# Softmax reciprocals in a two-layer attention kernel: spread through a scratch in HBM instead of out of SBUF rows

## The chip, the cores and the metric

The kernel runs on all 8 cores of one Trainium2 chip. Each core works alone on its share of the images; nothing is exchanged between cores. The metric is the device time in microseconds of the slowest core. The profile is one execution, shown for its slowest core, core 2.

## The reference

Two layers of the same form follow each other, each with its own weights. `x` has the shape (4, 32, 32, 768); there are 12 heads of 64 channels.

```python
def layer(x, Wqkv, b, Wproj, bproj, rel_pos_h, rel_pos_w):   # b is absent in layer 0
    q, k, v = heads((x @ Wqkv) + b)                # each (B * 12, 1024, 64)
    rel_h = einsum('bhwc,hkc->bhwk', q_image, Rh)  # Rh, Rw: gathered relative positions
    rel_w = einsum('bhwc,wkc->bhwk', q_image, Rw)
    bias = rel_h[..., :, None] + rel_w[..., None, :]
    attn = softmax(scale * einsum('bqc,bkc->bqk', q, k) + bias)
    return merge(einsum('bqk,bkc->bqc', attn, v)) @ Wproj + bproj

x = x + layer(groupnorm(x), ...layer 0...)
x = x + layer(groupnorm(x), ...layer 1...)
```

## The kernel before, in words

Two cores share an image. Both compute layer 0 for all 1024 tokens; in layer 1 each computes the queries of its own 512 tokens. A layer has four stages: group norm, the products for q, k and v (float32 products made of three passes over a high and a low part, lines 648 to 650), attention, and the output projection.

Attention goes in passes. A pass is one pair of heads and 512 queries, so layer 0 has 12 passes and layer 1 has 6. A pass has 8 steps, one for each tile of 128 keys. In a step TensorE computes the scores of the keys against the 1024 columns (two heads of 512 queries) in two pairs of matmuls (lines 700 and 703), ScalarE takes the exponential into one of eight buffers `probs` (line 955), and TensorE multiplies these with the values (line 713). The scores and exponentials run two steps ahead of the values: in step u of ScalarE's list stands the exponential of step u + 2. The denominators are sums over the keys: GpSimd adds the even buffers (lines 1360 and 1363), VectorE the odd ones (lines 1135 and 1138), VectorE joins both (line 1143), and TensorE sums over the partitions with a matmul by ones (line 730). The row maxima for a later pass are computed beside this: a maximum tile on TensorE (line 681) into one PSUM buffer, and its reduction on VectorE (line 1119); each waits for the other.

The sums of a pass end as four groups of 32 equal rows: partitions 32 i to 32 i + 31 hold the sums of the quarter i, 256 wide (2 heads of 2 halves). In the next pass VectorE takes the reciprocals of them in step 2 (line 1159, tile `recip_quarters`, part of `spare`). They are needed as `recip`, a tile of 128 partitions by 512: the 64 channels of the first head and the 64 of the second, each with the reciprocals of its head in every partition. This spread is done by DMAs from one partition to 64, a quarter each (line 395): two from ScalarE's queue in step 3, behind its exponential, two from GpSimd's queue between its adds of steps 4 and 6. In step 7 VectorE multiplies the output of the pass, `taken`, by `recip` (line 1164), and in the next step ScalarE may overwrite `taken` with the next output (`take_out`). The last pass of a layer doesn't use the spread; it has its own reciprocals (line 1172). So the spread runs in 16 passes.

Each engine works through its list in the order written; the list of a step is the function `attention_step` of that engine. Waits on semaphores stand in the list, and an engine that waits runs nothing behind the wait. A DMA is issued by the engine in whose list it stands and runs beside it. SP issues the large loads of each pass (line 502, the query channels for ScalarE's copies into `ring`, among them). The row of maxima for the next pass goes by four small DMAs out of `rowf` (line 386), two by ScalarE in step 1 and two by GpSimd.

Of the kernel before, what the change touches and what calls it, by code (L numbers as in the profile page):

```python
# [5 lines left out]
F32 = mybir.dt.float32  # L6
# [5 lines left out]
P = 128  # L12
# [8 lines left out]
HALF = 512  # L21
# [64 lines left out]
ROWS_BY_POOL = range(2)  # L86
ROWS_BY_ACT = range(2, P // HW)
COPIES_AT = {7: (0, 1), 1: (2,)}
RECIPS_AT, SPREAD_AT, NORMALISE_AT = 2, 3, 7
SPREADS_BY_ACT = (0, 1)  # L90
SPREADS_BY_POOL = (2, 3)


def steps_before(l, n):
# [4 lines left out]
def recips_before(l, n):  # L99

    return (PASSES[0] - 1) * l + n
# [43 lines left out]
def after(engine, sem, value):  # L145

    if value > 0:
        engine.wait_ge(sem, value)


def two_layers(nc, x, wqkv, wproj, qk_bias, v_bias, proj_bias, by_row, by_col, code_max, code_score, member,
               result):
    with ExitStack() as ctx:
# [3 lines left out]
        def sem(name):  # L157
            return ctx.enter_context(nc.semaphore(name))

        k_dram = nc.dram_tensor("k_scratch", (PAIRS, P, 2, S), F32, kind="Internal").ap()  # L160
        q_dram = nc.dram_tensor("q_scratch", (PAIRS, HD, 2, HALVES[0], 2, HALF), F32, kind="Internal").ap()
        r_dram = nc.dram_tensor("r_scratch", (PAIRS, 2, HW, 2, HALVES[0], 2, HALF), F32, kind="Internal").ap()
        PART = {"q": (1, 0), "k": (0, 1), "r": (0, 1)}

        max_code_dram = nc.dram_tensor("max_code_scratch", (HD, S), F32, kind="Internal").ap()
# [155 lines left out]
        pv_done = sem("pv_done")  # L321
        out_taken = sem("out_taken")
        recips_ready = sem("recips_ready")
        recip_loaded_by_act = sem("recip_loaded_by_act")
        recip_loaded_by_pool = sem("recip_loaded_by_pool")
        last_recip = sem("last_recip")
        an_ready = sem("an_ready")
        ah_ready = sem("ah_ready")
# [44 lines left out]
        def load_row(engine, l, n, parts, loaded):  # L373
# [10 lines left out]
            for b in parts:  # L384
                rows = slice(b * HW, (b + 1) * HW)
                engine.dma_start(to[:, :, rows], rowf[rows, :].bitcast(F32)).then_inc(loaded[e], 16)

        def spread_recips(engine, l, n, quarters, loaded):

            engine.wait_ge(recips_ready, recips_before(l, n) + 1)  # L390
            after(engine, an_ready, PASSES[0] * l + n)
            for i in quarters:
                e, half = i // 2, i % 2
                rows = recip_quarters[i * HW:i * HW + 1, :].rearrange("o (r s) -> o r s", r=1)
                engine.dma_start(recip[own[e], half * QUARTER:(half + 1) * QUARTER],
                                 rows.to_broadcast([1, HD, QUARTER])).then_inc(loaded, 16)

        def wait_for_recips(engine, count):

            engine.wait_ge(recip_loaded_by_act, 16 * len(SPREADS_BY_ACT) * count)  # L400
            engine.wait_ge(recip_loaded_by_pool, 16 * len(SPREADS_BY_POOL) * count)

        def place_of(l, n):

# [532 lines left out]
        def _(act):  # L937
# [32 lines left out]
            def row_out(l, n):  # L970
# [4 lines left out]
                    wait_for_row(act, (rows - 1) // PASSES[0], (rows - 1) % PASSES[0])  # L975
                copy(rowf[:, :], turned[:, :]).then_inc(row_ready, 1)

            def copy_channels(l, n, i):

                first = SET * (n % 2)  # L980
                if i == 0:
                    act.wait_ge(channels_loaded, 16 * ((PASSES[0] - 2) * l + n - 1))
                copy(ring[:, first + i, :], ring[:, first + SET - 1, :].bitcast(F32)).then_inc(ring_copied, 1)
# [30 lines left out]
            def attention_step(l, n, u):  # L1014
                ahead, v = n + (u + AHEAD) // STEPS, (u + AHEAD) % STEPS
                if n > 0 and u == 0:
                    take_out(l, n - 1)
                if ahead < PASSES[l]:
                    exps(l, ahead, v)
                of = n + (1 if u < SET else 2)  # L1020
                if 1 < of < PASSES[l]:
                    for i in COPIES_AT.get(u, ()):
                        copy_channels(l, of, i)
                if u == LATE and n + 1 < PASSES[l]:
                    row_out(l, n + 1)

                    load_row(act, l, n + 1, ROWS_BY_ACT, row_loaded_by_act)
                if n > 0 and u == SPREAD_AT:
                    spread_recips(act, l, n - 1, SPREADS_BY_ACT, recip_loaded_by_act)
                if u == LATE - 1 and n + 1 < PASSES[l]:  # L1030
                    spread_max(l, n + 1)
                if n == PASSES[l] - 1:
                    if u in W_AT:

                        act.wait_ge(max_done, steps_before(l, PASSES[l]))
                        act.wait_ge(sc_done, steps_before(l, PASSES[l] - 1))
                        w_high(l, W_AT[u])
                    if u in ATTN_AT:
                        c = ATTN_AT[u]

                        act.wait_ge(sc_done, steps_before(l, PASSES[l] - 1) + (0, 0, 6, 8)[c])
                        act.wait_ge(an_ready, PASSES[0] * l + (c + 1) * HALVES[l])
                        attn_high(l, c)
                    if u == STEPS - 1:

                        act.wait_ge(pv_done, steps_before(l, PASSES[l] - 1) + 2)
                        act.wait_ge(added, added_before(l, PASSES[l] - 1) + 1)
                        act.wait_ge(added_even, 3 * (PASSES[0] * l + PASSES[l] - 1) + 1)
                        act.wait_ge(an_ready, PASSES[0] * l + 5 * HALVES[l])
                        attn_high(l, 4)  # L1050
# [65 lines left out]
        def _(dve):  # L1116
# [37 lines left out]
            def recips(l, n):  # L1154
                dve.wait_ge(sums_done, PASSES[0] * l + n + 1)

                if recips_before(l, n) > 0:
                    wait_for_recips(dve, recips_before(l, n))
                dve.reciprocal(recip_quarters, ps[:, 7, 0:QUARTER]).then_inc(recips_ready, 1)

            def normalise(l, n):
                wait_for_recips(dve, recips_before(l, n) + 1)
                dve.wait_ge(out_taken, PASSES[0] * l + n + 1)
                dve.tensor_tensor(own_queries(l, n), taken, recip, ALU.mult).then_inc(an_ready, 1)

# [187 lines left out]
        def _(pool):  # L1353
# [27 lines left out]
            for l in range(LAYERS):  # L1381
                if l > 0:

                    pool.wait_ge(w_loaded[1], 16 * (CHUNKS // 2 * l + 1))
                    w_low(l, 0)
                    w_low(l, 1)
                    inverse_deviation(l)
                for j in range(1 + l, 9):
                    w_low(l, j)
                load_row(pool, l, 0, ROWS_BY_POOL, row_loaded)  # L1390
                for n in range(PASSES[l]):

                    pool.wait_ge(sc_done, steps_before(l, n) + 2)
                    load_bias_rows(pool, l, n, 2, bias_loaded[n % 2][0])
                    add_even(l, n, 2)

                    pool.wait_ge(sc_done, steps_before(l, n) + 4)
                    load_bias_rows(pool, l, n, 3, bias_loaded[n % 2][1])
                    if n + 1 < PASSES[l]:
                        load_row(pool, l, n + 1, ROWS_BY_POOL, row_loaded)  # L1400
                    add_even(l, n, 4)
                    if n > 0:
                        spread_recips(pool, l, n - 1, SPREADS_BY_POOL, recip_loaded_by_pool)
                    add_even(l, n, 6)


# [63 lines left out]
```

## Time and profile before

| what | value |
|---|---|
| time, median of 3 runs | 797.85 us (794.89 to 878.9) |
| profiled execution, device time | 795.61 us |
| its span on core 2, the slowest | 793.8 us (all cores 783.8 to 793.8) |
| granted TensorE clock on core 2 | 0.996 of full speed |
| PE, DVE, ACT, POOL busy | 95%, 64%, 40%, 31% of the span |
| spreads (line 395) | 32 issues on ScalarE's queue and 32 on GpSimd's, 64 KB each |

PE is TensorE, PEld its weight loads, DVE VectorE, ACT ScalarE, POOL GpSimd, SP SyncE; a q behind a name is the engine's sequencer, which issues DMAs. Times are in us from the start of the span.

### The profile page before, as it was taken

To read this page: it belongs to the slowest core of one execution; us is meant where nothing else is said; L and a number is where in the kernel's file an instruction comes from. 1 tells how busy PE (TensorE), PEld (TensorE's weight loads), DVE (VectorE), ACT (ScalarE), POOL (GpSimd) and SP (SyncE) were. 2 spreads that over 40 slices of the span, in tenths; PEclk is the share of its full clock that TensorE was granted. 3 is DMA by queue.
4 is the path that set the end of the run, shared out by engine and by line. 5 is a ranking of instruction groups with operands and counts; after the bars stand their busy time and mean duration, and the time that the engine had idled before them with its cause. 6 is when DMAs were issued, how large, how long until landed. Compare 5 with 4: busy or idle time off the path is not lost.

```text
span 793.8 us, 9822 instructions; the slowest of 8 cores (783.8 to 793.8 us)
## 1 busy us (share of the span) xinstructions
PE 751.8 (95%) x3770; PEld 518.7 (65%) x3770; DVE 509.1 (64%) x485; ACT 313.7 (40%) x373; POOL 245.9 (31%) x183
## 2 busy tenths in 40 slices
PE   2899999999899999998998999999999999999898
PEld 1688888998454555444544588688899964544456
DVE  4966733036688888887885964875310667888693
ACT  1522523112355555555554620524221045555540
POOL 0212112200455445543444330141211033544530
PEclk9999999999999999999999999999999999999999
DMA  8198589379756666676657742187763697887652
GB/s 241 41 246 270 157 279 308 119 213 214 225 116 174 185 176 194 142 210 121 205 89 197 187 164 78 57 210 221 217 236 124 181 288 237 218 245 152 188 114 79
DMA packets 65822, 145.22 MB, mean 183 GB/s; under 512 B 11344, under 2 KB 31952, under 8 KB 63824
## 3 DMA queue, kind: packets, MB, share of 16 engines
q1 hardware_dynamic: 57584, 135.38, 56.3%
q0 software_dynamic: 3904, 6.97, 5.0%
q10 hardware_dynamic: 4288, 2.25, 4.3%
q8 instruction: 30, 0.49, 0.3%
q14 instruction: 16, 0.13, 0.1%
HBM read 105.47 MB, written 35.13 MB: 177 GB/s over the span
## 4 chain that ended last, share of the span: by engine, by line
PE 71%; DVE 9%; DMA 9%; issue 6%; POOL 2%; ACT 2%; POOLq 0%; SPq 0%; ACTq 0%; DVEq 0%
PE ps L648 14%; PE ps L650 14%; PE ps L649 14%; PE ps L681 7%; PE ps L713 7%; PE ps L700 6%; PE ps L703 5%; DMA R<-r_scratch 4%; DVE nmax L1119 4%; DMA R<-q_scratch 3%; DVE accs L1135 2%; PE ps L796 2%; DMA attn<-in_x 1%; POOL accs L1360 1%; ACT R_float L955 1%
## 5 line engine op out<-in xcount | busy, mean ns | idle before, releaser
L1119 DVE TENSOR_REDUCE nmax<-ps 128x1 f32<-128x1024 f32 x144 | 174.8, 1214 | 130.4 <-PE ps L681 130.4
L648 PE MATMUL ps<-R 128*128 128x512 f32 (+1 forms) x648 | 222.3, 343 | 2.5 <-DVE R L1238 2.4
L650 PE MATMUL ps<-R 128*128 128x512 f32 (+1 forms) x648 | 221.5, 342 | 0.0
L649 PE MATMUL ps<-R 128*128 128x512 f32 (+1 forms) x648 | 221.3, 342 | 0.0
L955 ACT ACTIVATE R_float<-ps 128x1024 f32<-128x1024 f32 x144 | 142.5, 1023 | 151.8 <-PE ps L703 151.7
L713 PE MATMUL ps<-R_float,images 128*64 128x512 f32 x576 | 139.3, 605 | 1.3 <-ACT spare L939 1.3
L648 PEld LDWEIGHTS ps<-R 128*128 128x128 f32 x648 | 122.5, 189 | 23.9 <-issue 5.8
L649 PEld LDWEIGHTS ps<-R 128*128 128x128 f32 x648 | 122.5, 189 | 15.0
L650 PEld LDWEIGHTS ps<-R 128*128 128x128 f32 x648 | 122.6, 189 | 14.1
L1371 POOL TENSOR_TENSOR R<-wraw,R 128x1536 fp32r<-128x1536 f32 x17 | 61.9, 3644 | 205.5 <-ACT R L939 186.7
L681 PE MATMUL ps<-Kmax,R 128*128 128x512 f32 x288 | 99.6, 427 | 7.0 <-DVE nmax L1119 4.9
L1363 POOL TENSOR_TENSOR accs<-accs,R_float 128x1024 f32<-128x1024 f32 x36 | 85.9, 2385 | 61.5 <-ACT R_float L955 61.5
L700 PE MATMUL ps<-R 128*128 128x512 f32 x288 | 93.6, 407 | 10.7 <-DMA R<-r_scratch 9.9
L703 PE MATMUL ps<-R 128*128 128x512 f32 x288 | 91.0, 397 | 0.0
L681 PEld LDWEIGHTS ps<-Kmax,R 128*128 128x128 f32 x288 | 45.1, 189 | 63.5 <-DVE nmax L1119 48.7
L713 PEld LDWEIGHTS ps<-R_float,images 128*64 128x64 f32 x576 | 35.0, 136 | 69.3 <-issue 47.2
L700 PEld LDWEIGHTS ps<-R 128*128 128x128 f32 x288 | 53.4, 191 | 34.2 <-DMA R<-r_scratch 16.4
L1360 POOL TENSOR_TENSOR accs<-R_float 128x1024 f32<-128x1024 f32 x18 | 42.6, 2364 | 89.4 <-ACT R_float L955 89.4
L1138 DVE TENSOR_TENSOR accs<-accs,R_float 128x1024 f32<-128x1024 f32 x36 | 60.2, 1673 | 8.9 <-ACT R_float L955 8.9
L703 PEld LDWEIGHTS ps<-R 128*128 128x128 f32 x288 | 55.2, 192 | 13.0
L1285 DVE SCALAR_TENSOR_TENSOR R<-ps,qkb,R 128x1024 fp32r<-128x1024 f32 x12 | 15.4, 1283 | 62.0 <-ACT R L998 62.0
L939 ACT ACTIVATE R<-wraw 128x1536 fp32r<-128x1536 f32 x24 | 35.6, 1484 | 48.9 <-PE ps L650 25.0
(65 smaller groups left out, 579.8 us busy)
## 6 DMA issues: line engine op xcount, KB each, us to landing
wraw<-in_wqkv SPq DMA_DIRECT2D x18, 768.0 KB, 8.0
R<-r_scratch SPq DMA_DIRECT2D x54, 256.0 KB, 4.9
k_scratch<-R SPq DMA_DIRECT2D x12, 1024.0 KB, 6.0
R<-k_scratch SPq DMA_DIRECT2D x24, 512.0 KB, 8.2
R<-q_scratch SPq DMA_DIRECT2D x18, 512.0 KB, 7.2
R<-q_scratch SPq DMA_DIRECT2D x32, 256.0 KB, 6.3
q_scratch<-R SPq DMA_DIRECT2D x12, 512.0 KB, 10.7
r_scratch<-R SPq DMA_DIRECT2D x24, 256.0 KB, 6.8
```

Of the source, the lines that this page charges most:

```text
L648: pe.matmul(out, a[0], b[0], start=first, stop=False)
L649: pe.matmul(out, a[0], b[1], start=False, stop=False)
L650: return pe.matmul(out, a[1], b[0], start=False, stop=last)
L681: last = pe.matmul(dst[:, ks], Qm[n % 2][:, j * P:(j + 1) * P], Km(c)[:, ks], start=True, stop=True)
L700: pe.matmul(D(u % 2)[:, cols], K1[p % 2][e][:, ks], ring[:, SET * i + u % SET, cols], start=True, stop=False)
L703: last = pe.matmul(D(u % 2)[:, cols], K2[p % 2][e][:, ks], Q2[i][:, cols], start=False, stop=True)
L713: done = pe.matmul(ps[own[e], 6, :], v_head(2 * place_of(l, n)[0] + e)[:, u, :], probs[u][:, e * HALF:(e + 1) * HALF], start=u == 0, stop= ...
L955: act.activation(probs[u], D(u % 2), ACT.Exp, scale=SCALE).then_inc(probs_ready, 1)
L1119: dve.tensor_reduce(nmax[:, n % 2, j:j + 1], D(1) if spare and j % 2 else D(2), AX_X, ALU.max, negate=True).then_inc(max_taken, 1)
L1138: dve.tensor_tensor(acc, acc, probs[u], ALU.add).then_inc(added, 1)
L1363: pool.tensor_tensor(acc_even, acc_even, probs[u], ALU.add).then_inc(added_even, 1)
L1371: pool.tensor_tensor(wsplit(w_slot(j), 1), wraw[:, j % 2, :, :], wsplit(w_slot(j), 0), ALU.subtract).then_inc(ws_ready, 1)
```

## The change

The four spreads of a pass become three transfers, all on ScalarE's queue. In step 3, behind its exponential, ScalarE stores the four rows of reciprocals (4 partitions of 1 KB) to a scratch in HBM, `recip_dram`. In step 4, ahead of its exponential, it waits for that store to land and issues two spreads, one for each head: 2 KB of the scratch into each of 64 partitions. GpSimd's spreads are gone. VectorE's reciprocals wait for the store of the pass before, and its normalisation for the two spreads. The table of steps and the calls:

```diff
-RECIPS_AT, SPREAD_AT, NORMALISE_AT = 2, 3, 7
-SPREADS_BY_ACT = (0, 1)
-SPREADS_BY_POOL = (2, 3)
+RECIPS_AT, STORE_RECIPS_AT, SPREAD_AT, NORMALISE_AT = 2, 3, 4, 7
...
+        recip_dram = nc.dram_tensor("recip_scratch", (2, 2, QUARTER), F32, kind="Internal").ap()
...
+            def store_recips(l, n):
+                act.wait_ge(recips_ready, recips_before(l, n) + 1)
+                after(act, recips_spread, 32 * recips_before(l, n))
+                rows = recip_quarters[0:P:HW, :]
+                act.dma_start(recip_dram.rearrange("e h s -> (e h) s"), rows).then_inc(recips_stored, 16)
+
+            def spread_recips(l, n):
+                act.wait_ge(recips_stored, 16 * (recips_before(l, n) + 1))
+                after(act, an_ready, PASSES[0] * l + n)
+                for e in range(2):
+                    row = recip_dram[e:e + 1].rearrange("o h s -> o (h s)")
+                    act.dma_start(recip[own[e], :], row.to_broadcast([HD, HALF])).then_inc(recips_spread, 16)
...
                 if n > 0 and u == 0:
                     take_out(l, n - 1)
+                if n > 0 and u == SPREAD_AT:
+                    spread_recips(l, n - 1)
                 if ahead < PASSES[l]:
                     exps(l, ahead, v)
...
-                if n > 0 and u == SPREAD_AT:
-                    spread_recips(act, l, n - 1, SPREADS_BY_ACT, recip_loaded_by_act)
+                if n > 0 and u == STORE_RECIPS_AT:
+                    store_recips(l, n - 1)
...
             def recips(l, n):
                 dve.wait_ge(sums_done, PASSES[0] * l + n + 1)
-                if recips_before(l, n) > 0:
-                    wait_for_recips(dve, recips_before(l, n))
+                after(dve, recips_stored, 16 * recips_before(l, n))
                 dve.reciprocal(recip_quarters, ps[:, 7, 0:QUARTER]).then_inc(recips_ready, 1)
             def normalise(l, n):
-                wait_for_recips(dve, recips_before(l, n) + 1)
+                dve.wait_ge(recips_spread, 32 * (recips_before(l, n) + 1))
...
                     add_even(l, n, 4)
-                    if n > 0:
-                        spread_recips(pool, l, n - 1, SPREADS_BY_POOL, recip_loaded_by_pool)
                     add_even(l, n, 6)
```

## Rows read from the trace of the kernel before

**Rows 1.** The page: busy time of the engines, and the chain by engine.

```profile
PE 751.8 (95%) x3770; PEld 518.7 (65%) x3770; DVE 509.1 (64%) x485; ACT 313.7 (40%) x373; POOL 245.9 (31%) x183
...
PE 71%; DVE 9%; DMA 9%; issue 6%; POOL 2%; ACT 2%; POOLq 0%; SPq 0%; ACTq 0%; DVEq 0%
```

**Rows 2.** Timeline of VectorE, reciprocals only: start, duration, engine, line, operation.

```profile
249.64 1.74 DVE L1159 RECIPROCAL spare<-ps 128x256 f32<-128x256 f32 x1
271.13 1.74 DVE L1159 RECIPROCAL spare<-ps 128x256 f32<-128x256 f32 x1
291.87 1.74 DVE L1159 RECIPROCAL spare<-ps 128x256 f32<-128x256 f32 x1
...
354.15 1.74 DVE L1159 RECIPROCAL spare<-ps 128x256 f32<-128x256 f32 x1
377.27 1.74 DVE L1159 RECIPROCAL spare<-ps 128x256 f32<-128x256 f32 x1
```

**Rows 3.** Timeline of a plain pass; in brackets idle before, and releaser.

```profile
293.64 1.39 ACTq L395 DMA_DIRECT2D spare<-spare  x2
294.61 1.20 DVE L1138 TENSOR_TENSOR accs<-accs,R_float 128x1024 f32<-128x1024 f32 x1
296.43 1.96 ACT L955 ACTIVATE R_float<-ps 128x1024 f32<-128x1024 f32 x2 [3.40 <-PE ps L703]
297.54 2.36 POOL L1363 TENSOR_TENSOR accs<-accs,R_float 128x1024 f32<-128x1024 f32 x1 [1.98 <-ACT R_float L955]
298.98 2.00 DVE L1138 TENSOR_TENSOR accs<-accs,R_float 128x1024 f32<-128x1024 f32 x1
300.90 1.21 DVE L1119 TENSOR_REDUCE nmax<-ps 128x1 f32<-128x1024 f32 x1
302.17 0.30 PEld L681 LDWEIGHTS ps<-Kmax,R 128*128 128x128 f32 x2 [0.41 <-DVE nmax L1119]
304.30 0.68 DVE L1164 TENSOR_TENSOR attn<-spare 128x512 f32<-128x512 f32 x1
```

**Rows 4.** Groups by line: busy, mean ns | idle before, releaser.

```profile
L1363 POOL TENSOR_TENSOR accs<-accs,R_float 128x1024 f32<-128x1024 f32 x36 | 85.9, 2385 | 61.5 <-ACT R_float L955 61.5
```

**Rows 5.** Timeline of ScalarE: ends of layer 0 and of layer 1.

```profile
419.34 1.17 ACTq L395 DMA_DIRECT2D spare<-spare  x2
424.73 1.02 ACT L955 ACTIVATE R_float<-ps 128x1024 f32<-128x1024 f32 x1 [5.05 <-PE ps L703]
...
441.04 1.12 ACTq L395 DMA_DIRECT2D spare<-spare  x2
442.28 1.49 ACT L939 ACTIVATE R<-wraw 128x1536 fp32r<-128x1536 f32 x1 [1.44 <-PE ps L703]
443.67 1.93 ACT L955 ACTIVATE R_float<-ps 128x1024 f32<-128x1024 f32 x2
...
737.79 1.33 ACTq L395 DMA_DIRECT2D spare<-spare  x2
741.92 1.94 ACT L955 ACTIVATE R_float<-ps 128x1024 f32<-128x1024 f32 x2 [3.79 <-PE ps L703]
```

**Rows 6.** Landings: line 642; 451 (97-98); ScalarE's 386: all, 395-400; 395.

```profile
DMA to landing us min/median/max: 2.0/2.0/3.7
...
DMA to landing us min/median/max: 3.1/3.4/3.8
...
DMA to landing us min/median/max: 4.1/5.2/7.9
...
DMA to landing us min/median/max: 4.3/4.4/4.4
...
DMA to landing us min/median/max: 4.4/6.6/10.4
```

**Rows 7.** Windows: length, busy PE to POOL, clock, DMA share, GB/s.

```profile
395.50:398.00 2.50, 2.50 (x12) 1.80 (x10) 2.50 (x3) 0.78 (x1) 1.87 (x4) 1.00 0.38 103
```

**Rows 8.** Chain that ended last, in order of time: start, duration, what.

```profile
255.13 7.98 DMA R<-q_scratch
```

More of the change, by code:

```diff
@@ L323, in two_layers @@
         recips_ready = sem("recips_ready")
-        recip_loaded_by_act = sem("recip_loaded_by_act")
-        recip_loaded_by_pool = sem("recip_loaded_by_pool")
+        recips_stored = sem("recips_stored")
+        recips_spread = sem("recips_spread")
         last_recip = sem("last_recip")
@@ L386, in load_row @@
                 engine.dma_start(to[:, :, rows], rowf[rows, :].bitcast(F32)).then_inc(loaded[e], 16)
[L388 to L401, printed above, removed]
         def place_of(l, n):
```

## The prediction, made before the changed kernel was run

> **What bounds the kernel now.** I read the page first: TensorE is busy 95% of the span and carries 71% of the chain that ended last, VectorE 9%, ScalarE only 2% [rows 1]. So whatever ends later must end up delaying TensorE, and the question is through whom. Next came the recurring pass of attention. The starts of the reciprocal give its length: 20.7 us from 271.13 to 291.87 [rows 2]. There are 18 passes (12 and 6); the changed code runs in 16, all but the first of each layer.
>
> Then I followed one plain pass by the timeline [rows 3]. The reciprocal ends at 291.87 + 1.74 = 293.61. ScalarE issues its two spreads at 293.64; the next exponentials (steps 6 and 7 of the pass, one line of two) start at 296.43, when their scores are done, so ScalarE has 2.79 us between the two and uses some 1.2 to 1.4 of it. GpSimd adds step 6 from 297.54 to 299.90, right behind the first exponential (296.43 + 1.96/2 + a little). VectorE's add of step 7 begins at 298.98 but takes 2.00 us and ends at 300.98, about 1.08 after GpSimd ends. The same line takes 1.20 at 294.61, where GpSimd is not adding, so it hardly advances while GpSimd adds, and its end hangs on GpSimd's end. The maximum behind it ends at 302.11, and TensorE's weights for the next maximum tile go in at 302.17 after an idle of 0.41 put down to just that maximum. So there is a chain without slack: exponential 6, GpSimd's add, VectorE's add, VectorE's maximum, TensorE. TensorE's own direct need of these exponentials (their PSUM banks and their probabilities) comes some 2.5 us later than they end and is not what matters.
>
> **The change, part by part.**
>
> *Taken out: four spreads, two on ScalarE's queue and two on GpSimd's.* GpSimd spends about 1.1 us a pass on its two, but its add behind them sat idle waiting for ScalarE's exponential (61.5 us over all adds of that line) [rows 4]. In the plain pass GpSimd waits 1.98 us before the add [rows 3]. I count zero for this. Were the cover gone, it would be worth that 1.1 us per pass.
>
> *Moved: who issues.* ScalarE now issues one store behind the exponentials of step 3 and two spreads ahead of those of step 4. The two spreads cost what the old two do, 1.17 us [rows 5]; the store's own issue lies inside its time to landing. Past SP's queue nothing moves.
>
> *Added: a wait.* ScalarE waits for the store to land before it issues the spreads, and it is an in-order engine. Queued behind that wait are exponentials 6 and 7, hence the chain above. With L from the store's issue to its landing, exponential 6 starts 0.04 (wake-up) + L + 1.17 + 0.12 after the reciprocal's release; the 0.12 is what lies between the end of an issue and the next activation (441.04 + 1.12 to 442.28 [rows 5]). That is L + 1.33 against 2.79 today: it is late by d = L - 1.46, and since the chain has no slack each plain pass lengthens by d.
>
> *What is L?* The trace has no small store to HBM out of ScalarE's queue. From below: the stores of line 642 out of SBUF, 256 KB on SP's queue in quiet stretches, land in 2.0 us in the median, and the first two of line 451, 256 KB amid more traffic, in 3.1 and 3.8 [rows 6]. From above: the row transfers on ScalarE's own queue, also 4 KB and a few us earlier in the same pass, take 5.2 in the median and 4.1 at the least [rows 6], and 4.3 to 4.4 in a pass with little other traffic, at a DMA share of 0.38 [rows 7]. These write 128-byte pieces into one partition, the store four pieces of 1 KB, so I expect it to be quicker; it leaves by the same queue, so I don't expect 2.0. I take 3.1, in the middle between 2.0 and 4.1. A gain in this term is excluded, since L below 1.46 is below every row.
>
> The Trainium skill (SBUF — State Buffer, The DMA setup-cost knee) says that a transfer pays about 2 us whatever its size, mostly for the confirmation of the last byte. For 4 KB that would give L of 2.0 by estimate, the lower bound here; the quiet stores agree, the row transfers of 4 KB do not.
>
> *The sum with L = 3.1, d = 1.64.*
> - Twelve plain passes (nine in layer 0, three in layer 1, all with a gap of 2.77 to 2.81 between issue and exponential but one with 3.11): 12 x 1.64 = 19.7.
> - Two of these passes already run long: 249.64 to 271.13 is 21.5 and 354.15 to 377.27 is 23.1 [rows 2]. There the load of the query channels ends last (7.98 us in the chain, from 255.13 [rows 8]), and it is issued before the delay sets in. They hide 0.8 and up to 2.4, here 0.8 + 1.6 = 2.4, to be taken off.
> - The second-last pass of each layer has no maximum tiles and waits for scores: 424.73 - 419.34 = 5.39 in layer 0, no cost; 741.92 - 737.79 = 4.13 in layer 1, 3.1 + 1.33 - 4.13 = 0.3 [rows 5].
> - The last pass of each layer: 443.67 - 441.04 = 2.63 [rows 5] (the other layer has 2.64), and the weight split that ScalarE does in between moves under the store's flight. Late by 3.1 + 1.33 - 2.63 = 1.8, and there TensorE waits for those probabilities themselves: 2 x 1.8 = 3.6.
>
> Sum: 19.7 - 2.4 + 0.3 + 3.6 = 21.2 us. With L = 2.0 (d = 0.54) the same steps give 6.5 - 1.1 + 1.4 = 6.8; with L = 4.1, 31.7 - 3.2 + 1.3 + 5.6 = 35.4; with L = 5.2, 44.9 - 3.2 + 2.4 + 7.8 = 51.9.
>
> *The spreads' landing.* The normalisation starts 304.30 - 293.61 = 10.7 after the reciprocal [rows 3], and later by d. The second new spread leaves 3.1 + 0.6 after it, so 10.7 + 1.6 - 3.7 = 8.6 us are left. The old ones land in 6.6 in the median, the slowest in 10.4 [rows 6]. The new ones move the same 256 KB in half as many pieces, out of HBM. I count zero; at 10.4 the normalisation of that pass would be late by 1.8. VectorE's new wait ahead of the reciprocal asks for a store of the pass before: zero.
>
> **How this stands to the times.** The profiled execution took 795.6 us, its span 793.8. 795.6 + 21.2 = 816.8. That execution lies 2.2 below the median of the runs shown (797.85) and 0.7 above the lowest, so I forecast 817 without adding the difference. About 2% is what a measurement of this kernel can tell from no change, some 16 us, and the steps above reach 16 at L = 2.7.
>
> **The rivals.**
>
> *The store lands like the quiet ones.* L of 2.0 to 2.7: 802 to 812, not slower by the bound. For it: the direction to HBM, the small size, and that the old spreads, which filled the queues at this point, are not yet issued. Against it: in most passes SP has loads queued just then, and nothing in ScalarE's queue lands below 4.1. Chance 0.38.
>
> *The queue decides, not the direction.* L of 4.1 to 5.2, as the rows on the same queue: 831 to 847. For it: same queue, size and moment. Against: the tiny pieces of those transfers. It needs no new mechanism, and it decides from L = 2.7 up together with my forecast. Chance 0.18.
>
> *The loads get lighter and the wait is hidden.* Fewer, larger pieces free the DMA engines while the channel loads run. Its price is bounded by the long passes, 0.8 + 2.4 = 3.2 us, and a L of 2.0 costs 6.8: 799 at best. To be faster by over 2% it would have to shorten something the trace doesn't show waiting. Chance 0.04, of which I give all to "faster" as the price of what I have not seen.
>
> *The change does not do what it says,* by the wait being met before ScalarE comes to it: ScalarE has nothing between store and wait in plain passes, so I give it no chance of its own.
>
> **How the numbers follow.** Forecast (L 2.7 to 4.1, 812 to 831): 0.40. Slower by over 2%: 0.40 + 0.18, less a little for other slack, 0.57. Within 2%: 0.39. Faster: 0.04. The range takes the case of the quiet store down to its end of 802 and the case of the busy queue as far as 834, which leaves out the rest of it.
>
> **What would show it.** In the changed profile: the line of the store with its landing (L, 3.1 here); the exponentials of steps 6 and 7 starting L + 1.33 after the reciprocal ends instead of 2.79, with idle put down to the store; GpSimd's and VectorE's adds and TensorE's maximum tile moved by the same d; plain passes of 22.3 in place of 20.7; the two long passes hardly longer; the normalisation not waiting for the spreads. The prediction is wrong if the exponential moves and the pass doesn't (there is slack I have not seen), if L lies outside 2.0 to 5.2, or if the normalisation waits for spreads that land later than the old.

## The result, and the profile after

The changed kernel takes 839.5 us in the median of six runs (834.43 to 855.44), the kernel before 796.27: a ratio of 1.0525, 95% interval 1.0490 to 1.0559. It is slower, as forecast, but by twice as much, and outside the range of 802 to 834. Ratios, here and below, leave out executions in which the cores of a die showed a lower granted clock (of these six the one of 855.44 us, at 0.95 on two cores), so they are not quotients of the medians. The profiled execution took 834.43 us, 5 below that median, with a span of 832.6 on its slowest core: 38.8 more than before. That is core 7 here and was core 2 before; core 7 alone went from 793.4 to 832.6, 39.2 more. Where lengths of passes are set side by side below, both are those of core 7.

First the page of the kernel after: the busy time of the engines, and the chain that ended last, by engine and by line.

```profile
PE 765.3 (92%) x3770; PEld 521.0 (63%) x3770; DVE 514.9 (62%) x485; ACT 314.5 (38%) x373; POOL 230.8 (28%) x151
...
PE 61%; DVE 15%; DMA 10%; issue 8%; ACT 3%; ACTq 2%; POOL 0%; SPq 0%; DVEq 0%; POOLq 0%
PE ps L632 14%; PE ps L634 13%; PE ps L633 13%; DMA recip_scratch<-spare 6%; PE ps L665 6%; PE ps L697 5%; DVE nmax L1121 4%; DVE accs L1140 3%; PE ps L684 3%; PE ps L687 3%; DVE spare L1160 2%; DMA R<-r_scratch 2%; ACT R_float L939 2%; DVE
```

Against [rows 1] TensorE falls from 71% to 61% of the chain. The store of the reciprocals (line 968), a transfer of 4 KB, is in it with 6% of the span, some 50 us, and VectorE rises from 9% to 15%. The engines have no more to do than before; TensorE's added busy time (13.5 us) goes in part with its clock, below.

Next the reciprocals of the kernel after, by VectorE's timeline (start, duration, engine, line), to set against [rows 2].

```profile
253.24 1.74 DVE L1160 RECIPROCAL spare<-ps 128x256 f32<-128x256 f32 x1
281.53 1.74 DVE L1160 RECIPROCAL spare<-ps 128x256 f32<-128x256 f32 x1
308.18 1.74 DVE L1160 RECIPROCAL spare<-ps 128x256 f32<-128x256 f32 x1
...
382.29 1.74 DVE L1160 RECIPROCAL spare<-ps 128x256 f32<-128x256 f32 x1
404.16 1.74 DVE L1160 RECIPROCAL spare<-ps 128x256 f32<-128x256 f32 x1
```

The pass that takes 20.74 us in [rows 2] (271.13 to 291.87; 20.71 on core 7) is the one that now runs from 281.53 to 308.18, 26.65 us. The pass from 382.29 takes 21.87; it was long before, 23.12 on core 2 in [rows 2] and 21.12 on core 7. The pass from 281.53 on, by the timelines of the engines, answers to [rows 3] (idle before and its releaser in brackets):

```profile
282.88 2.74 SPq L455 DMA_DIRECT2D Kmax<-k_scratch  x2
283.30 0.54 ACTq L968 DMA_DIRECT2D recip_scratch<-spare  x1
289.08 1.13 ACTq L976 DMA_DIRECT2D spare<-recip_scratch  x2
290.33 1.94 ACT L939 ACTIVATE R_float<-ps 128x1024 f32<-128x1024 f32 x2 [7.27 <-PE ps L697]
291.44 2.40 POOL L1364 TENSOR_TENSOR accs<-accs,R_float 128x1024 f32<-128x1024 f32 x1 [6.85 <-ACT R_float L939]
292.31 2.60 DVE L1140 TENSOR_TENSOR accs<-accs,R_float 128x1024 f32<-128x1024 f32 x1 [3.39 <-ACT R_float L939]
294.84 1.21 DVE L1121 TENSOR_REDUCE nmax<-ps 128x1 f32<-128x1024 f32 x1
296.10 0.73 PE L665 MATMUL ps<-Kmax,R 128*128 128x512 f32 x2 [2.50 <-DVE nmax L1121]
296.76 3.59 PE L697 MATMUL ps<-R_float,images 128*64 128x512 f32 x8
298.24 0.68 DVE L1165 TENSOR_TENSOR attn<-spare 128x512 f32<-128x512 f32 x1
```

The store is issued at 283.30, and the spreads that wait for it only at 289.08: L, from issue to the end of the wait, is 5.78. The exponentials of steps 6 and 7 start 1.25 after that. The bracket puts their idle time down to TensorE's matmuls of L697, which had ended by 289.52; ScalarE's own spreads were issued by 290.21, so what ended last is the store ahead of these. GpSimd's add, VectorE's add, its maximum and TensorE's tile follow in the order that the prediction gives. The normalisation at 298.24 waits for nothing: the spreads are not late.

GpSimd's adds of that line, which idled 61.5 us in [rows 4], idle almost twice as long, by the groups of the kernel after:

```profile
L1364 POOL TENSOR_TENSOR accs<-accs,R_float 128x1024 f32<-128x1024 f32 x36 | 87.4, 2428 | 113.1 <-ACT R_float L939 113.1
```

The new spreads land sooner than the old ones of [rows 6] (4.4/6.6/10.4):

```profile
DMA to landing us min/median/max: 2.9/5.0/7.4
```

L can be read in each pass as the time from ACTq's L968 to its L976. For the twelve plain passes, with d = L - 1.46 as the prediction has it, and the length from one reciprocal to the next beside that of the same pass before (core 7 of both):

| reciprocal at | L | d | length after | before |
|---|---|---|---|---|
| 229.23 | 3.15 | 1.69 | 24.01 | 20.71 |
| 253.24 | 7.58 | 6.12 | 28.29 | 22.21 |
| 281.53 | 5.78 | 4.32 | 26.65 | 20.71 |
| 308.18 | 5.38 | 3.92 | 24.58 | 20.72 |
| 332.76 | 3.33 | 1.87 | 22.51 | 21.40 |
| 355.27 | 6.25 | 4.79 | 27.02 | 20.71 |
| 382.29 | 2.69 | 1.23 | 21.87 | 21.12 |
| 404.16 | 7.07 | 5.61 | 27.67 | 20.74 |
| 431.83 | 1.64 | 0.18 | 19.68 | 19.58 |
| 709.55 | 2.15 | 0.69 | 21.32 | 20.72 |
| 730.87 | 2.17 | 0.71 | 21.36 | 21.01 |
| 752.23 | 1.64 | 0.18 | 19.67 | 19.59 |
| sum | 48.8 | 31.3 | 284.6 | 249.2 |

The mean of L is 4.07. The lengths grow by 35.4 us, d alone gives 31.3. Four passes (from 229.23, 281.53, 355.27 and 404.16) grow by more than d, together by 6.1. In each of them, and in the one from 253.24, which was long before, the granted clock of TensorE falls for some 4 us, here by windows of the kernel after (length, busy time of PE to POOL, clock, DMA share, GB/s):

```profile
241.90:245.50 3.60, 3.60 (x13) 0.84 (x16) 2.10 (x3) 0.73 (x2) 0.00 (x0) 0.53 0.34 109
...
296.70:300.30 3.60, 3.60 (x11) 0.78 (x11) 2.21 (x3) 0.00 (x0) 0.00 (x0) 0.53 0.35 109
...
319.00:326.00 7.00, 4.50 (x24) 1.80 (x23) 6.16 (x5) 4.41 (x5) 1.61 (x2) 1.00 0.31 100
```

At 0.53 nearly all of a window runs at the lower level of 1.2 GHz. The eight matmuls of L697 take 3.59 at 296.76, and 1.94 elsewhere in the same pass: 1.65 lost. Just before, TensorE had waited 1.32 for the exponentials and 2.50 for the maximum. In the pass from 308.18 (d of 3.92) the clock did not fall, the third line, though TensorE had waited nearly as long there, 1.13 and 2.50. Nor does the length of one wait decide: 1.66 came ahead of the fall in the pass from 229.23, and after 1.84 in the pass from 332.76 the clock stayed up. What decides is not shown.

### The profile page after: what moved, and what is told of

Read it like the earlier page. It is cut to its first block, busy times and chain, and to the rows that moved or that the text cites. A ratio compares the mean times of both kernels' runs of the same rounds, so it can differ in the third digit from the quotient of the medians.

```text
span 832.6 us, 9806 instructions; the slowest of 8 cores (821.1 to 832.6 us)
## 1 busy us (share of the span) xinstructions
PE 765.3 (92%) x3770; PEld 521.0 (63%) x3770; DVE 514.9 (62%) x485; ACT 314.5 (38%) x373; POOL 230.8 (28%) x151
## 4 chain that ended last, share of the span: by engine, by line
PE 61%; DVE 15%; DMA 10%; issue 8%; ACT 3%; ACTq 2%; POOL 0%; SPq 0%; DVEq 0%; POOLq 0%
PE ps L632 14%; PE ps L634 13%; PE ps L633 13%; DMA recip_scratch<-spare 6%; PE ps L665 6%; PE ps L697 5%; DVE nmax L1121 4%; DVE accs L1140 3%; PE ps L684 3%; PE ps L687 3%; DVE spare L1160 2%; DMA R<-r_scratch 2%; ACT R_float L939 2%; DVE accs L1137 2%; ACTq L976 2%
## 5 line engine op out<-in xcount | busy, mean ns | idle before, releaser
L697 PE MATMUL ps<-R_float,images 128*64 128x512 f32 x576 | 147.2, 634 | 1.0 <-ACT R_float L939 1.0
L665 PE MATMUL ps<-Kmax,R 128*128 128x512 f32 x288 | 101.3, 433 | 21.7 <-DVE nmax L1121 19.6
L684 PE MATMUL ps<-R 128*128 128x512 f32 x288 | 94.0, 408 | 19.9 <-ACT R_float L939 10.4
L687 PE MATMUL ps<-R 128*128 128x512 f32 x288 | 92.7, 404 | 0.0
L1140 DVE TENSOR_TENSOR accs<-accs,R_float 128x1024 f32<-128x1024 f32 x36 | 69.2, 1923 | 36.7 <-ACT R_float L939 36.7
L697 PEld LDWEIGHTS ps<-R_float,images 128*64 128x64 f32 x576 | 36.3, 142 | 74.4 <-issue 55.8
```

What stands on the lines that cost most here:

```text
L665: last = pe.matmul(dst[:, ks], Qm[n % 2][:, j * P:(j + 1) * P], Km(c)[:, ks], start=True, stop=True)
L684: pe.matmul(D(u % 2)[:, cols], K1[p % 2][e][:, ks], ring[:, SET * i + u % SET, cols], start=True, stop=False)
L687: last = pe.matmul(D(u % 2)[:, cols], K2[p % 2][e][:, ks], Q2[i][:, cols], start=False, stop=True)
L697: done = pe.matmul(ps[own[e], 6, :], v_head(2 * place_of(l, n)[0] + e)[:, u, :], probs[u][:, e * HALF:(e + 1) * HALF], start=u == 0, stop= ...
L1140: dve.tensor_tensor(acc, acc, probs[u], ALU.add).then_inc(added, 1)
```

## The experiments

Theory A, the one to be tried: ScalarE's wait for the store, with exponentials 6 and 7 queued behind it, is the whole loss, and L is long where loads that SyncE has issued before the store are still under way. The rivals: the traffic of the scratch; the direction to HBM; the count of ScalarE's issues; who waits. Eleven kernels, each against the kernel before on the same chip (796.1 to 797.3 us):

| kernel | median us | ratio | 95% interval |
|---|---|---|---|
| 1 as after, no wait for this pass's store | 800.41 | 1.0033 | 1.0013 to 1.0053 |
| 2 before, plus store and wait | 823.94 | 1.0348 | 1.0313 to 1.0384 |
| 3 wait and spreads ahead of step 6 | 804.69 | 1.0096 | 1.0066 to 1.0126 |
| 4 SyncE's loads wait for the store | 811.49 | 1.0208 | 1.0157 to 1.0259 |
| 5 as 1, waiting for a copy inside SBUF | 841.69 | 1.0569 | 1.0546 to 1.0591 |
| 6 before, all four spreads by ScalarE | 814.19 | 1.0207 | 1.0174 to 1.0240 |
| 7 before, SyncE's loads held back | 802.11 | 1.0083 | 1.0052 to 1.0114 |
| 8 wait and spreads ahead of step 5 | 814.03 | 1.0212 | 1.0182 to 1.0243 |
| 9 wait and spreads by GpSimd, ahead of an add | 812.45 | 1.0163 | 1.0127 to 1.0198 |
| 10 store by SyncE, ahead of its loads | 807.53 | 1.0137 | 1.0105 to 1.0170 |
| 11 wait and spreads by GpSimd, behind that add | 814.06 | 1.0217 | 1.0181 to 1.0252 |

### Is it the wait?

**1: no wait for this pass's store.** Two halves of the scratch; the spreads read what the pass before stored, which landed long ago, so a pass is normalised with the reciprocals of the pass before. Only the very first spread still waits.

```
-                act.dma_start(recip_dram.rearrange(...), rows)...
+                act.dma_start(recip_dram[recips_before(l, n) % 2].rearrange(...), rows)...
-                act.wait_ge(recips_stored, 16 * (recips_before(l, n) + 1))
+                i = recips_before(l, n)
+                act.wait_ge(recips_stored, 16 * max(1, i))
...
-                    row = recip_dram[e:e + 1].rearrange(...)
+                    row = recip_dram[max(0, i - 1) % 2, e:e + 1].rearrange(...)
```

> The changed kernel with two scratches used in turn: each spread reads what the pass before stored, so ScalarE has nothing to wait for (the reciprocals used are those of the pass before; the very first spread alone waits). All transfers, issues and their order stay. Theory A (the wait of ScalarE for the store, ahead of the exponentials, is the loss): ratio to the kernel before 0.995 to 1.005, exponentials of steps 6 and 7 some 2.8 us after the reciprocal ends, no stretch with a lower granted clock inside attention. Rival B (the new transfers themselves, a third issue on ScalarE or spreads that land late for the normalisation): stays near 1.05.

1.0033: store, spreads and the third issue on ScalarE cost 0.3% or less. The first pass, the one that still waits, is by itself 4.0 us longer than before (24.76 and 20.73 on core 0, the slowest here). Nearly all of the 5.25% hangs on the wait.

**2: before, plus store and wait.** The four spreads out of SBUF rows stay; ScalarE also stores, and at its step 4 waits for the store, ahead of exponentials 6 and 7.

```
+                if n > 0 and u == SPREAD_AT + 1:
+                    act.wait_ge(recips_stored, 16 * (recips_before(l, n - 1) + 1))
                 if ahead < PASSES[l]:
                     exps(l, ahead, v)
...
+                    store_recips(l, n - 1)
                     spread_recips(act, l, n - 1, SPREADS_BY_ACT, recip_loaded_by_act)
```

> The kernel before, its four spreads untouched, plus the store to the scratch in step 3 (read by nobody) and ScalarE's wait for it ahead of the exponential of step 4. Theory A: the exponentials start L + 0.2 after the reciprocal ends where that is over 2.8; with the landings of the changed kernel (1.6 to 7.6 us in the plain passes) the delays add up to some 20 us, up to 27 with the lower clock behind long waits: ratio 1.02 to 1.035. Rival B: 1.00 to 1.005.

ScalarE's timeline of one pass of this kernel: the store, the two spreads, then nothing for 5.4 us until the store has landed.

```profile
249.97 0.54 ACTq L984 DMA_DIRECT2D recip_scratch<-spare  x1
250.60 1.25 ACTq L397 DMA_DIRECT2D spare<-spare  x2
257.29 1.94 ACT L957 ACTIVATE R_float<-ps 128x1024 f32<-128x1024 f32 x2 [7.94 <-DMA recip_scratch<-spare]
```

1.0348: the wait alone makes the kernel slow. It is less than in the change. One reason can be read from the lists: here the spreads are issued ahead of the wait, not behind it. That is 1.17 us in a pass that is late, 14 us or 1.8% at most over the twelve plain passes as an estimate, and the difference of the two ratios is 1.8%. The landings differ between the two kernels as well, so this is not taken apart.

### What sets the landing?

**5: a copy inside SBUF.** As 1, but ScalarE waits for a copy of the same four 1 KB rows to another place of SBUF, issued just ahead of the store.

```
...
+                act.dma_start(spare[0:P:HW, 1, HALF:HALF + QUARTER], rows).then_inc(copied_in_sbuf, 16)
...
+                act.wait_ge(copied_in_sbuf, 16 * (i + 1))
...
```

> As e1 (spreads read the reciprocals of the pass before, so those are used), plus a copy of the same four rows to free columns of spare, SBUF to SBUF, issued ahead of the store; ScalarE waits for this copy where the changed kernel waits for the store. Theory C (the backlog that SP has queued sets the landing, whatever the target): landings of 1.6 to 2.5 us in passes with little queued and 5 to 8 in those behind the loads of keys, ratio 1.035 to 1.06. Rival D (writing to HBM beside loads is what is slow): landings at most 2.5 us everywhere, ratio 1.003 to 1.015.

SyncE's and ScalarE's timelines, one pass (L461 and L462 are loads of keys, L969 the copy, L980 the spreads):

```profile
249.19 0.57 SPq L462 DMA_DIRECT2D R<-k_scratch  x1
249.80 0.47 SPq L461 DMA_DIRECT2D R<-k_scratch  x1
250.31 0.57 SPq L462 DMA_DIRECT2D R<-k_scratch  x1
...
250.55 0.58 ACTq L969 DMA_DIRECT2D spare<-spare  x1
...
259.04 1.15 ACTq L980 DMA_DIRECT2D spare<-recip_scratch  x2
```

The copy lands 8.49 us after its issue here; over the twelve plain passes it takes 1.70 to 8.49, 4.44 in the mean, and it is long and short in the same passes as L is in the change. The ratio is 1.0569. HBM as the target is not the cause.

**4: SyncE's loads wait for the store.**

```
+                if n > 0:
+                    sp.wait_ge(recips_stored, 16 * (recips_before(l, n - 1) + 1))
                 if keys and l == 0:
                     load_keys(p + 1)
                 next_max_ops(l, n + 3)
```

> The changed kernel, with SP waiting for the store to land before it issues the loads of keys (layer 0) and of the next maximum operands of that pass. Theory C (the landing of the store is set by what SP has queued just ahead of it): the store lands in 1.6 to 2.5 us in nearly all passes, the exponentials are late by some 0.2 to 1 us, ratio 1.005 to 1.025 (loads that now come later may cost a part). Rival D (a small store to HBM out of this queue is slow and variable by itself): landings stay spread over 1.6 to 7.6 us and the ratio at 1.04 to 1.055.

ScalarE's timeline, a pass in which L was 7.58 in the change:

```profile
251.29 0.54 ACTq L970 DMA_DIRECT2D recip_scratch<-spare  x1
252.93 1.28 ACTq L978 DMA_DIRECT2D spare<-recip_scratch  x2
254.33 1.94 ACT L941 ACTIVATE R_float<-ps 128x1024 f32<-128x1024 f32 x2 [3.91 <-PE ps L689]
```

L is 1.64 here, and 1.63 to 1.70 in all twelve plain passes. The exponentials are 0.25 late, and still the kernel is 2.1% slower. What the trace shows in its place: the loads of the query channels are now issued behind all of it, and ScalarE waits for them. These waits on core 3, the slowest of this kernel, first in the kernel before, then in this one (us in total, times, longest):

```profile
ACT R L939 <- DMA R<-q_scratch: 5.2, 7, 1.2
```

```profile
ACT R L925 <- DMA R<-q_scratch: 32.7, 10, 8.0
```

**7: before, with SyncE's loads held back to the reciprocals,** with no scratch at all, for the price of holding back.

```
+                if n > 0:
+                    sp.wait_ge(recips_ready, recips_before(l, n - 1) + 1)
                 if keys and l == 0:
                     load_keys(p + 1)
```

> The kernel before, with SP waiting for the reciprocals of a pass before it issues the loads of keys (layer 0) and of the next maximum operands, as in e4 but without store, scratch or wait on ScalarE. Theory: what e4 still loses is the load of the query channels that comes to stand behind the later loads (11.2 us in two of its passes), so this loses about the same: ratio 1.012 to 1.022. Rival: it is the remaining wait for the store: 1.00 to 1.004.

1.0083, between the two expectations: below 1.012 and above 1.004. ScalarE waits 23.6 us for the query channels on core 2, where it was 12.4 before. So holding back the loads is 0.8 of the 2.1% in 4; the rest, where the loads stand a landing further back, is not taken apart.

**10: the store by SyncE, ahead of its loads** (in the last pass of a layer ScalarE keeps it).

```
+                if n > 0:
+                    store_recips(sp, l, n - 1)
                 if keys and l == 0:
                     load_keys(p + 1)
```

> The kernel after, with the store issued by SyncE ahead of its key and maximum loads instead of by ScalarE; the last pass of each layer keeps ScalarE's. Theory A (the store is slow because loads issued before it are still under way): the store lands 1.6 to 2.3 us after its issue in every pass, the loads go one wait for the reciprocals later (that alone cost 0.8%), and the exponentials are 0.2 to 0.9 us late: ratio 1.008 to 1.016. Rival (loads that share the DMA engines slow the store whichever comes first): 3 us and more in the passes with key loads, exponentials 2 us and more late there, ratio 1.02 to 1.035.

SyncE's and ScalarE's timelines of the pass in which L was 7.58 in the change:

```profile
250.59 0.55 SPq L373 DMA_DIRECT2D recip_scratch<-spare  x1
251.18 0.51 SPq L468 DMA_DIRECT2D R<-k_scratch  x1
251.73 0.57 SPq L469 DMA_DIRECT2D R<-k_scratch  x1
...
252.23 1.14 ACTq L978 DMA_DIRECT2D spare<-recip_scratch  x2
253.50 1.94 ACT L949 ACTIVATE R_float<-ps 128x1024 f32<-128x1024 f32 x2 [3.36 <-PE ps L697]
```

Loads of keys are issued right behind the store, and it lands 1.64 after its issue all the same: 1.63 to 2.23 in the twelve plain passes. What is ahead of the store counts, not what comes behind it on the same queue, and the rival that sharing slows it, whichever comes first, falls so far; loads issued behind it on another queue are in no run by themselves. Of the 1.37%, 0.8 would again be the price of holding back the loads, as in 7 (ScalarE waits 24.5 us for the query channels on core 3, 5.2 before); the rest is not settled.

### Where the wait stands

**8 and 3: at ScalarE's steps 5 and 6** in place of step 4. At step 5 exponential 7 stands behind the wait, at step 6 those of the next pass.

```
-RECIPS_AT, STORE_RECIPS_AT, SPREAD_AT, NORMALISE_AT = 2, 3, 4, 7
+RECIPS_AT, STORE_RECIPS_AT, SPREAD_AT, NORMALISE_AT = 2, 3, 5, 7
```

> The changed kernel with the wait and both spreads one step later, ahead of the exponential of step 5: exponential 6 runs on time and with it GpSimd's add, only exponential 7 stands behind the wait. Theory A: the wait is hidden up to some 3.8 us of landing; five passes land later by 1.6 to 3.8 us, with 1.2 of issues behind, and a lower clock after the longest: ratio 1.012 to 1.028, between e3 (1.0096) and the changed kernel. Rival (any wait ahead of the normalisation costs the same): 1.04 to 1.055.

> The changed kernel with the wait and both spreads two steps later, ahead of the exponential of step 6 (which belongs to the next pass). Theory A: the exponentials 6 and 7 run on time, the wait is hidden up to some 6 us of landing; what is late next is the normalisation, whose spreads leave about 5 us after the reciprocal and need 5: ratio 1.00 to 1.012. Rival B: no change against 1.05.

At steps 4, 5 and 6 the wait costs 5.25, 2.1 and 1.0%, the later the cheaper, though L in the longest pass is 7.58, 7.43 and 7.91. At step 6 what still waits, by the trace, is another engine: the normalisation, which waited for nothing in the change, now waits for the spreads. Its group in kernel 3:

```profile
L1165 DVE TENSOR_TENSOR attn<-spare 128x512 f32<-128x512 f32 x16 | 11.1, 691 | 30.1 <-DMA spare<-recip_scratch 30.1
```

**9: the wait and the two spreads by GpSimd, between its adds.**

```
                     add_even(l, n, 4)
+                    if n > 0:
+                        spread_recips(l, n - 1)
                     add_even(l, n, 6)
```

> The kernel after, with its two spreads and the wait for the store moved from ScalarE to GpSimd, behind GpSimd's addition of step 4. Theory A (the price of the wait is what stands behind the waiting instruction on its engine): GpSimd ends that addition about 8.1 us after the reciprocals start, the store has landed by 3.4 to 9.4 us after them, so GpSimd waits at most some 1.3 us; no exponential is late; the spreads land 13 to 15.5 us after the reciprocals, where the normalisation of the kernel before started at 12.43, so the normalisation is 0.7 to 3 us late in most passes, which in the experiment with spreads at step 6 cost 1.0% for 30 us of such waits. Ratio 1.003 to 1.012, granted clock as before. Theory B (the round trip and its traffic itself cost what was lost, whoever waits): ratio above 1.02.

1.0163, above what A expected, by a mistake in the expectation: the add that ends 8.1 us after the reciprocals is the one behind this place, not the one ahead of it. GpSimd's timeline shows it waiting with that add queued behind:

```profile
259.89 1.05 POOL L1362 DMA_DIRECT2D spare<-recip_scratch  x2 [7.40 <-DMA recip_scratch<-spare]
260.96 2.36 POOL L1354 TENSOR_TENSOR accs<-accs,R_float 128x1024 f32<-128x1024 f32 x1
```

The reciprocals of this pass start at 249.81: the add comes 11.15 us after them instead of 5.67. The exponentials are on time. It is the same fault one engine further on, so place and theory had to be told apart once more.

**11: the same behind that add,** where GpSimd's next add comes 16 us after the reciprocals.

```
                     add_even(l, n, 6)
+                    if n > 0:
+                        spread_recips(l, n - 1)
```

> As the experiment with GpSimd's spreads, but with the wait and the two spreads behind GpSimd's addition of step 6. There the wait stood ahead of that addition (it started 5.7 us after the reciprocals before and up to 11.2 us after them in that run: the addition taken for step 4's was step 6's), and the ratio was 1.0163. Here the addition starts 5.7 and ends about 8.1 us after the reciprocals, the store has landed by 3.4 to 9.4 us, and GpSimd's next addition comes some 16 us after them. Theory A (the price of the wait is what stands behind the waiting instruction): additions and exponentials on time, the spreads issued at 8.1 to 10 us, the normalisation 0 to 3 us late as it was in that run: ratio 1.003 to 1.012. Theory B (the late normalisation, not the late additions, made that run slow): ratio 1.014 to 1.018, as there.

1.0217, above both expectations. The trace is of the longest of the five executions (822.76 us, the median is 814.06). Exponentials (4.56 after the reciprocals) and adds (5.67) are on time and nothing stands behind GpSimd's wait; it waits only 3.5 us in all. What is late now is the end of the round trip. A pass of layer 1, by the timelines of GpSimd, SyncE, VectorE, ScalarE and TensorE:

```profile
719.52 0.82 SPq L461 DMA_DIRECT2D R<-k_scratch  x1
...
720.41 1.05 POOL L1362 DMA_DIRECT2D spare<-recip_scratch  x2
...
730.81 0.69 DVE L1155 TENSOR_TENSOR attn<-spare 128x512 f32<-128x512 f32 x1 [5.87 <-DMA spare<-recip_scratch]
731.42 1.22 DVE L1111 TENSOR_REDUCE nmax<-ps 128x1 f32<-128x1024 f32 x1
...
731.60 0.60 ACT L923 ACTIVATE spare<-ps 128x512 f32<-128x512 f32 x1 [5.57 <-DVE attn L1155]
...
732.79 0.70 PE L665 MATMUL ps<-Kmax,R 128*128 128x512 f32 x2 [4.33 <-DVE nmax L1111]
733.42 3.62 PE L697 MATMUL ps<-R_float,images 128*64 128x512 f32 x8
```

The spreads are issued amid SyncE's loads of keys, the second lands 9.8 us after its issue, and the normalisation waits 5.87 for them (45.5 us over all passes). Behind it on VectorE stands the next maximum, and TensorE waits 4.33 for that and then runs at a granted clock of 0.53 from 733.4 to 737.0. This is read from the trace; no run takes the late normalisation away. By it theory A has to be widened: the wait costs what is queued behind it on whichever engine takes it, and behind a landing that is late the next wait, at the end of the round trip, has its own queue.

### Four spreads on one engine

**6: before, all four spreads by ScalarE,** no scratch, no new wait.

```
-SPREADS_BY_ACT = (0, 1)
-SPREADS_BY_POOL = (2, 3)
+SPREADS_BY_ACT = (0, 1, 2, 3)
+SPREADS_BY_POOL = ()
...
```

> The kernel before with all four spreads out of the SBUF rows issued by ScalarE in step 3, none by GpSimd; no store, no wait for a landing on ScalarE. Theory A (taking two issues off GpSimd and giving them to ScalarE is hidden, four issues of some 0.6 us fit in the 2.8 us ahead of the exponential): ratio 0.997 to 1.004. Rival E (the issues count): 0.98 if GpSimd's 1.1 us a pass were on the path, 1.01 to 1.02 if ScalarE's were.

1.0207. ScalarE's timeline of one pass, and then the issue times of all 64 (min/median/max in ns):

```profile
360.77 3.94 ACTq L394 DMA_DIRECT2D spare<-spare  x4
364.84 1.94 ACT L953 ACTIVATE R_float<-ps 128x1024 f32<-128x1024 f32 x2 [4.86 <-PE ps L701]
```

```profile
L394 ACTq DMA_DIRECT2D spare<-spare x64: 471/619/2195, 230.0 to 776.2; - x64
```

Four issues take 2.5 to 4.2 us in the plain passes, not four times 0.58, because a single one can take up to 2.20. They outlast the slot of 2.79 us, and the exponential is up to 1.5 late (here 1.3: 5.84 after the reciprocals instead of 4.56). The plain passes take 259.5 us in sum, on the same core (4) 251.0 before. So the slot that the prediction found is real, and what outlasts it costs, a wait or issues. The two new spreads with the store (0.54 and 1.13) did not fill it in kernel 1.

No kernel with the scratch came below the kernel before, and kernel 1, which takes away the wait and all it does, doesn't either; so no better version was tried.

## Why the prediction missed

**What held.** The chain (exponential 6, GpSimd's add, VectorE's add, its maximum, TensorE) and the formula for the delay: with the L of each pass the exponentials start some L + 1.28 after the reciprocal (L + 1.33 was counted), and where the clock stays up the pass grows by d less 0.06 to 0.36, the passes aside that were long before. Kernels 1 and 2 show the wait as the cause. GpSimd's two issues gave nothing back, and the normalisation does not wait, both counted as zero. One aside did not hold: TensorE waits for the exponentials themselves too (10.4 us in all, 1.32 in the pass shown), above all in the five plain passes in which they are 3.9 us late or more.

**The step that failed: "I take 3.1".** The term of the twelve plain passes, 19.7 us, came to 31.3, because L was 4.07 in the mean. The choice of rows went wrong in two ways. It took one L for all passes, where L runs from 1.64 with nothing under way ahead, below the lower bound of 2.0, to between 5.4 and 7.6 in five passes, above the upper bound of 5.2. In four of the five SyncE has issued the four loads of keys within 3.1 us ahead of the store, in the fifth (from 281.53) a load into `Kmax` 0.42 ahead of it. By windows of the kernel after, the same store with L of 7.58, and with 1.64:

```profile
255.00:262.60 7.60, 6.56 (x28) 2.97 (x24) 4.54 (x4) 0.00 (x0) 0.94 (x1) 1.00 0.91 206
...
433.60:435.30 1.70, 1.56 (x9) 0.59 (x6) 1.70 (x2) 0.00 (x0) 0.92 (x1) 1.00 0.01 2
```

The DMA share is 0.91 in the one and 0.01 in the other. And it weighed rows by size, direction and queue. None of them decides: with all three the same, L runs from 1.64 to 7.58 over the passes, another target doesn't shorten it (kernel 5), and ahead of the loads it is 1.64 on either queue (kernels 4 and 10). The moment decides, and the rows issued at just this moment were the old spreads themselves, at 4.4/6.6/10.4 [rows 6]. Pass by pass they held the pattern. These are ScalarE's two old spreads on core 7 before, in the pass whose L became 7.58 and in the one whose L became 1.64:

```profile
DMA to landing us min/median/max: 8.9/9.1/9.4
...
DMA to landing us min/median/max: 4.5/5.1/5.7
```

The quicker of the two took 7.1 us or more in four of the five long passes (5.0 in the one from 281.53) and at most 5.2 in the seven others. As transfers of 64 KB they show which passes would be long, not by how much. The range was too narrow for the same reason. The prediction even named it ("in most passes SP has loads queued just then") and used it only against the rival with the shorter L.

The rival "the queue decides" gave 831 to 847, where the result lies, but not for its reason: ScalarE's queue lands the store in 1.64 us where nothing of SyncE's is under way ahead of it.

The Trainium skill (DMA: Bandwidth & Descriptors, Queues, rings and completion order) says that a transfer's semaphore is raised by a write that lands only after every earlier write of the same DMA engine, from whichever queue. Kernels 4, 5 and 10 agree with it: 1.64 us ahead of the loads of keys, on ScalarE's queue and on SyncE's, and behind them up to 7.58 to HBM in the change and up to 8.49 within SBUF. No run tells whether the data or only the write to the semaphore was late. The Trainium skill's figure of about 2 us, which the prediction quotes (SBUF — State Buffer, The DMA setup-cost knee), compares with 1.64 for the store where nothing else moves.

**The term that was missing: TensorE's clock.** In five passes waits of TensorE were followed by a stretch at the lower clock, about 1.5 us each: 6.1 us beyond d in four of them, and 1.5 more in the pass from 253.24, by its matmuls (2.95 and 1.22 where 1.94 and 0.73 are usual), which that pass, long before, hides. In sum some 7.5. No experiment takes this apart from the waits; it is read from the trace.

**The small terms.** On core 7 the long passes hide 1.5 (from 253.24), 0.8 (from 332.76) and 0.5 (from 382.29), 2.7 in sum, where 2.4 was taken off. The five others fall short of d by 0.7 together. The second-last passes cost 0.8 and 1.5, where 0.0 and 0.3 were counted, since L was 5.88 and 6.36 there. From the last reciprocal of layer 0 to the first of layer 1 it is 0.5 more, from that of layer 1 to the end nothing, where 1.8 was counted for each: L was at most 1.65 in these two. In sum 31.3 + 7.5 - 2.7 - 0.7 + 2.3 + 0.5 = 38.2, against 39.2 measured on the span of core 7; the other 1.1 lies ahead of the first reciprocal (228.17 before, 229.23 after). Some 5 of the 22.5 us by which the forecast fell short of the median are no part of this: the profiled execution after lies that far below its median, and the forecast was made from a profiled execution without adding such a difference. A slip in the sums of the prediction changes no reading: with L = 5.2 the second-last pass of layer 0 is late by 1.1 too, which makes that sum 53.0 and the upper end of that rival 849.

## What to carry to other kernels

A transfer that an in-order engine waits for has no duration of its own: read it off the transfers that leave at the same moment of the same stretch, pass by pass, and look at what other queues have issued just ahead of it. Count what is queued behind the wait, then follow the round trip (store, wait, spreads, normalisation) to its end and count what is queued there. And where a new wait makes TensorE stand still, look in the windows at its clock afterwards, and add that as a term of its own.

## What the runs showed of the hardware that was not expected

A store of 4 KB takes 1.64 us with nothing under way ahead of it (kernel 4, and two plain passes of the change) and up to 7.58 behind the loads of keys, 256 and 512 KB each, on another queue. Loads issued behind it on its own queue do not slow it (1.63 to 2.23, kernel 10). A copy of the same rows inside SBUF is no quicker (1.70 to 8.49, kernel 5). A single issue on ScalarE's queue, 0.58 to 0.62 us in the median, takes up to 2.20 when four follow each other (kernel 6). After waits of TensorE of 1.32 and 2.50 us the granted clock was 0.53 over the next 3.6 us; after waits of 1.13 and 2.50 in the next pass it stayed at 1.00.
